# Four more blocks of the second attention pass with fp32 probabilities and one fp32 product

**Profiler page.** The page is one execution under the profiler, slowest core; times in us unless marked ns, Lnnn a source line. Parts: engine busy times, 40 slices in busy tenths (PEclk is TensorE's granted clock), DMA queues, the critical chain, the costliest instruction groups (busy, mean ns, idle before and its releaser), DMA issues.

```text
span 225.2 us, 4009 instructions; the slowest of 8 cores (223.9 to 225.2 us)
## 1 busy us (share of the span) xinstructions
PE 215.1 (95%) x1470; PEld 186.0 (83%) x1470; DVE 146.6 (65%) x362; ACT 107.1 (48%) x216; POOL 75.9 (34%) x66
## 2 busy tenths in 40 slices
PE   7898899999999999999999997999999989999995
PEld 2587899999999999999899995667656677878884
DVE  1389895656568788684687577798845455553451
ACT  2398579633451593473932422642777712322220
POOL 8239798985004332222222304220012020242220
PEclk9999999999999999999999999999999999999999
DMA  6999996000000000000001000000000000000000
GB/s 146 285 327 319 326 338 200 1 3 0 0 3 0 0 4 0 3 0 0 3 0 48 0 4 1 0 3 0 0 0 0 3 1 0 3 0 0 23 3 25
DMA packets 5492, 11.67 MB, mean 52 GB/s; under 512 B 736, under 2 KB 2144, under 8 KB 5472
## 3 DMA queue, kind: packets, MB, share of 16 engines
q1 hardware_dynamic: 5040, 11.14, 15.8%
q10 hardware_dynamic: 432, 0.26, 0.6%
HBM read 11.14 MB, written 0.26 MB: 51 GB/s over the span
## 4 chain that ended last, share of the span: by engine, by line
PE 82%; DVE 9%; DMA 3%; issue 2%; DVEq 2%; ACT 1%; SPq 1%; POOL 0%
PE acc L560 5%; PE acc L561 5%; PE acc L562 5%; PE g_ps L470 5%; PE g_ps L471 4%; PE g_ps L472 4%; PE bank L451 4%; PE acc L684 3%; DMA w_in<-in_w 3%; PE bank L660 3%; PE acc L495 2%; PE acc L496 2%; PE g_ps L458 2%; PE acc L497 2%; PE bank L653 2%
## 5 line engine op out<-in xcount | busy, mean ns | idle before, releaser
L1085 POOL TENSOR_TENSOR hid<-hid,R 128x512 f32<-128x512 f32 x12 | 15.5, 1288 | 65.6 <-DVE hid L882 51.3
L1066 POOL TENSOR_TENSOR w_lo<-w_in,w_hi 128x768 fp32r<-128x768 f32 x17 | 31.9, 1894 | 8.9 <-ACT w_hi L702 8.7
L1077 POOL TENSOR_TENSOR hid<-hid,spread 128x512 f32<-128x512 f32 x12 | 15.5, 1291 | 39.3 <-DVE hid L857 39.3
L470 PE MATMUL g_ps<-xt_hi,w_hi 128*128 128x256 f32 x92 | 26.2, 285 | 1.7 <-DVE w_lo L840 0.8
L560 PE MATMUL acc<-w_hi,h_hi 128*128 128x256 f32 x96 | 27.4, 285 | 0.0
L561 PE MATMUL acc<-w_lo,h_hi 128*128 128x256 f32 x96 | 27.1, 282 | 0.0
L562 PE MATMUL acc<-w_hi,h_lo 128*128 128x256 f32 x96 | 27.0, 282 | 0.0
L702 ACT ACTIVATE h_hi<-t_ps 128x512 fp32r<-128x512 f32 x22 | 13.1, 596 | 27.7 <-PE t_ps L451 15.6
L471 PE MATMUL g_ps<-xt_lo,w_hi 128*128 128x256 f32 x92 | 25.7, 279 | 0.0
L472 PE MATMUL g_ps<-xt_hi,w_lo 128*128 128x256 f32 x92 | 25.7, 279 | 0.0
L840 DVE TENSOR_TENSOR h_lo<-t_ps,h_hi 128x512 fp32r<-128x512 f32 x22 | 15.1, 688 | 13.1 <-ACT h_hi L702 13.0
(11 more groups left out here) (185 smaller groups left out, 620.0 us busy)
## 6 DMA issues: line engine op xcount, KB each, us to landing
w_in<-in_w SPq DMA_DIRECT2D x23, 384.0 KB, 12.4
X<-in_x SPq DMA_DIRECT2D x3, 128.0 KB, 8.2
w_in<-in_w SPq DMA_DIRECT2D x3, 128.0 KB, 4.5
qkv_in<-in_qkv SPq DMA_DIRECT2D x1, 384.0 KB, 15.5
proj_in<-in_proj SPq DMA_DIRECT2D x1, 256.0 KB, 15.4
mask<-in_mask SPq DMA_DIRECT2D x1, 256.0 KB, 2.6
out_y<-X SPq DMA_DIRECT2D x2, 128.0 KB, 1.7
X<-in_x ACTq DMA_DIRECT2D x1, 128.0 KB, 3.3
```

What stands on the lines that cost most here:

```text
L470: nc.tensor.matmul(dst, hi, xt_hi[:, c, cols], start=(c == 0), stop=False)
L1066: tt(w_lo[:, p, :], w_in[:, p, :], w_hi[:, p, :].bitcast(F32), ALU.subtract).then_inc(split_rest, 1)
L1077: tt(h, h, spread[1].unsqueeze(1).broadcast_to([P, PER, FT]), ALU.mult).then_inc(weighted, 1)
```

**Timings so far.**

| | before |
|---|---|
| time, median of 3 runs (lowest to highest) | 227.46 us (227.31 to 229.21) |
| the profiled execution, its time | 227.01 us |
| its span on the slowest core (all cores) | 225.2 us (223.9 to 225.2) |
| TensorE matmuls busy | 215.1 us (95%) |
| VectorE busy | 146.6 us (65%) |
| ScalarE busy | 107.1 us (48%) |
| GpSimd busy | 75.9 us (34%) |
| share of the chain that ended last: TensorE, VectorE | 82%, 9% |

**Task.**

```
x = x + 0.5 * ffn(layernorm(x))      # 32 experts, top 8 by router softmax, I = 96, silu(g) * u
x = x + attention(layernorm(x))      # 16 heads of 16, 4 key/value heads, rope, causal mask
x = x + 0.5 * ffn(layernorm(x))      # the same weights as the first
...
scores = jnp.einsum('bhqd,bhkd->bhqk', q, k) * scale
scores = jnp.where(causal, scores, jnp.finfo(scores.dtype).min)
attn = jax.nn.softmax(scores, axis=-1)
y = jnp.einsum('bhqk,bhkd->bhqd', attn, v)
```

**Change tried.** The list IN_ONE names the blocks of the second pass whose probabilities are kept whole in fp32 and multiplied in one fp32 product. It grows from eight to twelve: the blocks of key tile 1 join, one for each of the four groups of heads. Their four "lo" steps are taken out of VectorE's list; all other steps keep their order, on every engine.

```diff
 DVE_ORDER = [
...
-    ("lo", 2, 0, 1), ("s", 2, 11), ("s", 2, 12), ("lo", 2, 0, 3), ("s", 2, 13), ("gated", 3), ("s", 2, 14), ("s", 2, 15), ("lo", 2, 1, 1),
-    ("m", 2, 1), ("lo", 2, 1, 3), ("gated", 4), ("lo", 2, 2, 1), ("h lo", 2), ("lo", 2, 2, 3), ("up", 3), ("lo", 2, 3, 1), ("back", 2, 0),
-    ("lo", 2, 3, 3), ("h lo", 3), ("gated", 5), ("back", 2, 1), ("turn", "y", 2), ("up", 4), ("proj", 2), ("stats", "2", 2), ("up", 5),
...
+    ("s", 2, 11), ("s", 2, 12), ("lo", 2, 0, 3), ("s", 2, 13), ("gated", 3), ("s", 2, 14), ("s", 2, 15), ("m", 2, 1), ("lo", 2, 1, 3), ("gated", 4),
+    ("h lo", 2), ("lo", 2, 2, 3), ("up", 3), ("back", 2, 0), ("lo", 2, 3, 3), ("h lo", 3), ("gated", 5), ("back", 2, 1), ("turn", "y", 2), ("up", 4),
...
-IN_ONE = [(2, 0, 0), (2, 0, 2), (2, 1, 0), (2, 1, 2), (2, 2, 0), (2, 2, 2), (2, 3, 0), (2, 3, 2)]
+IN_ONE = [(2, 0, 0), (2, 0, 1), (2, 0, 2), (2, 1, 0), (2, 1, 1), (2, 1, 2), (2, 2, 0), (2, 2, 1), (2, 2, 2), (2, 3, 0), (2, 3, 1), (2, 3, 2)]
```

**Outcome.** The kernel now needs 0.54% more time.

The changed kernel takes 228.51 us (median of 21 runs), the kernel before 227.31 us (21 runs): a ratio of 1.0054, 95% interval 1.0042 to 1.0066. That is 1.2 us slower, with an interval of 1.0 to 1.5 us (0.0042 and 0.0066 of 227.31).

A forecast was written before the change was run, and what follows sets the result against it. The prediction took TensorE to bound the second attention pass, about 158 to 181 us; four blocks at 0.39 us more made 227.46 + 1.6 = 229.0 us, slower by 0.7%, with a range of 228.0 to 229.7.

The forecast's parts named there:

- 4 x 0.39 = 1.56: TensorE, second attention pass: 0.86 us product for 0.47 us pair, 0.39 us more per block, 1.6 us in all.
- nothing which only relieves VectorE or ScalarE can end earlier inside the stage: Second attention pass, about 158 to 181 us: TensorE bounds, so relieving only VectorE or ScalarE ends nothing earlier there.
- 2.8 and 2.4: Four blocks: 2.8 us of subtractions off VectorE and 2.4 us of exponentials off ScalarE, both off the path.
- the latencies behind the last product are merely shifted: After the second pass's last product: gather, back, projection and norm only start later, as orders are kept.
- strongest way to the other side: 158 to 163 us: VectorE may set TensorE's inputs; freed 2.8 us gives back the whole 1.6 us, about 227.4 us.
- a part of that, some tenths: Second pass: VectorE's relief gives back some tenths of the 1.6 us, called likelier than all of it.
- The wait that it feared on the far side: Second pass: a product starting sooner after its exponential meets a wait the low part's product hid, some tenths more.

The follow-up runs named there:

- the relief alone: Kernel before without the four blocks' second exponentials and subtractions, fp32r pair kept with both products on the high part: stretch 51.15 us against 51.56.

**Why the prediction held, and where one step missed.**

The main cause of the slowdown is TensorE's dearer product. In each of four blocks an fp32 product of 0.86 us took the place of two fp32r products of 0.24 + 0.23 us, in a stage (158 to 181 us) where TensorE was busy for 23.00 of 23.00 us and the chain of waits ran through it. With this replacement alone, and all exponentials and subtractions kept, the stretch around the stage (from VectorE's "weights" step at about 134 us to its addition of the projection at about 186) grew from 51.56 to 53.14 us: 1.58 us, where the prediction had 4 x 0.39 = 1.56 (written as 1.6; its sum of 229.0 goes by 1.56). An fp32 product of 512 columns takes 0.86 / 0.23 = 3.7 times an fp32r one here. The Trainium skill (FP8 and Floating Point Precision, TensorE Precision Notes) says that true fp32 goes through the array in four passes; if an fp32r product is taken as one pass, these rows agree within a tenth.

The prediction said that nothing which only relieves VectorE or ScalarE can end earlier inside the stage. That held within 0.05 us: with the relief alone VectorE was busy for 2.6 us less and ScalarE for 1.8 us less (the prediction had 2.8 and 2.4, from sums of single instructions, whose records overlap), TensorE was still full, and the way from "weights" to the second "back" step behind the stage took 46.93 us for 46.98.

The step that missed was "the latencies behind the last product are merely shifted". One of them shrank: in the second "back" step, where VectorE makes rows of the last heads' sums by a copy, a reciprocal, an addition and a multiplication, TensorE's way from its first transposes to those of the rows fell from 2.20 to 1.84 us. So a term of the sum was 0 where -0.36 us was measured; with the 1.58 us of the products and the 0.05 us of the relief that makes the 1.17 us by which the stretch grew. Of the 0.5 us between the forecast of 229.0 us and the measured 228.51 us (a ratio of 1.0054), this is the larger part; the other 0.15 us lie in the starting time, 227.46 us from three runs, where 21 runs gave 227.31.

The cause of the 0.36 us is where a pause falls. The change took four instructions from VectorE's program, and the 0.43 us pause that VectorE makes further on no longer fell between the reciprocal and the addition of that step, on the only path to TensorE's next transposes. Both ways were measured: four empty instructions added to the kernel before took the gap away, and the stretch became 0.38 us shorter; four added to the changed kernel brought the gap back, and it became 0.37 us longer.

The prediction's strongest way to the other side was that VectorE's relief gives the price back, and it held a part of that, some tenths, likelier than all of it. A few tenths did come back, but not for that reason: with all the relief kept and four empty instructions in VectorE's program in place of the four that were taken out, they were gone. The wait that it feared on the far side, for a product that starts sooner after its exponential, did not show: up to the second "back" the changed kernel took no longer than the one with the product alone, 48.51 against 48.55 us.

The profile before could have told. Its chain had a 0.43 us piece of "issue", time in which the engine waits for nothing that the profile shows, in the middle of "back", and TensorE a wait of 0.3 us for the rows that "back" makes. A pause that waits for no engine and lies on the chain need not survive a change in the number of instructions ahead of it.

**What to carry to other kernels.**

Where one engine is full and the chain runs on it, price a trade by that engine alone: four blocks at 0.39 us more cost 1.58 us, and 2.6 and 1.8 us of busy time saved on two other engines bought 0.05 us inside the stage. Before a trade of a few tenths of a per cent, look in the chain for pieces of "issue" on an engine that runs its instructions in order: taking or adding instructions ahead of them can move them, and here that was worth 0.36 us, a quarter of what the products cost. A kernel that is compared at this level should also be tried with a few empty instructions, lest the shift be taken for the effect of the change.

**What the runs showed of the hardware.**

VectorE's pauses went by the place in its program. Counted in the built programs, waits and drains (instructions that do no work of their own) included, its two pauses in the kernel before stand ahead of its instructions 312 (0.50 us, at 134 us, in all six programs) and 440 (0.43 us, in the second "back"): 128 apart. The second one moved with the count: in the three programs where the addition of the second "back" is instruction 440 (the kernel before, the one with the product alone changed, the changed kernel with four drains) the gap stands ahead of it, and in the three others, where the addition is instruction 436 or 444, there is none. Shifts by other numbers than four were not tried.

What happens in the pause is not shown outright, but it goes with code loading. An instruction packet of about 8 KB follows it, here in the busy table of the kernel before, core 7, and of the changed kernel, core 0 (the last number is the DMA traffic in GB/s):

```profile
183.00:183.25 0.25, 0.07 (x1) 0.00 (x0) 0.23 (x1) 0.00 (x0) 0.00 (x0) 1.00 0.11 33
```

```profile
185.25:185.50 0.25, 0.25 (x3) 0.07 (x1) 0.00 (x0) 0.23 (x1) 0.00 (x0) 1.00 0.08 33
```

In finer slices it comes at 183.20 us in the kernel before, 1.1 us after the pause began at 182.12, and about as long after it on the other seven cores. In the changed kernel it comes at 185.30 us; at the same distance the pause would have begun at about 184.2 us, while VectorE had the multiplication to do and then had to wait 1.01 us for ScalarE anyway. In the kernel before with four drains it came at 178.1 us on core 4, so the pause would have begun at about 177.0 us, while VectorE was busy until 177.98 with a multiplication and a subtraction; it was expected in the wait ahead of "back", and that detail was wrong. These two places are estimates and not seen. In all three cases they lie right behind the last drain ahead of instruction 440: the packet comes 1.1, 1.2 and 1.3 us after the end of the last work ahead of that drain. That would fit a program that is read ahead of the engine only as far as the next drain, which is argued and not shown.

The Trainium skill (Runtime: NRT & Kernel Launch, Instruction fetch mechanics) says that instruction memory is refilled in blocks of 16 KiB, 256 instructions, and that crossing a block's end is mostly hidden. Here the pauses are 128 instructions apart and the packets half that size. If the pause is such a crossing, it was hidden in the three kernels where VectorE had queued work or a longer wait; between a drain and the addition behind it, it cost 0.43 us on VectorE and 0.36 us of the kernel. The measurement decides.
